# Two chained recurrences: the order of the input loads and of the sums of x is changed

### What does this kernel compute?

```python
xw = einsum('ntd,dh->nth', x, Wx) + b              # layer 0
h0[t] = tanh(xw[t] + h0[t-1] @ Wh)
z = x + h0
gate = sigmoid(h1[t-1] @ Wh1.T + z[t] @ Wz1.T + b1)   # layer 1, W = [Wh1, Wz1]
h1[t] = tanh(h1[t-1] * (1 - alpha) + gate * z[t])
out = z + h1
```

### What does the change do?

The loads are cut anew: x of 7, 0 and 1 come with the second load, wh is alone in the third, x of 2 to 4 are the fourth. SyncE issues the last three loads when the second has landed. TensorE multiplies x of 0 and 1 ahead of the first recurrence product, x of 2 between the two recurrence products, and x of 3 and 4 ahead of step 0; the biases of these sums are added ahead of the gates, and ScalarE and TensorE wait for other counts of them. The spread of layer 1's bias is made earlier, and one seed of layer 1 is written by VectorE where ScalarE wrote it.

```diff
-LOADS = (("vectors", "x5", "x6", "wx0"), ("x7", "wx1"), ("x0", "wh0", "wh1"), ("x1", "x2", "x3", "x4"), ("w1z0", "w1z1"), ("w1h0", "w1h1"))
+LOADS = (("vectors", "x5", "x6", "wx0"), ("x7", "x0", "x1", "wx1"), ("wh0", "wh1"), ("x2", "x3", "x4"), ("w1z0", "w1z1"), ("w1h0", "w1h1"))
...
-        x_banks = {6: acc0[0], 7: acc0[1], 0: acc1[1][:, 0, :], 1: acc1[0][:, 0, :], 3: acc1[1][:, 0, :]}
+        x_banks = {6: acc0[0], 7: acc0[1], 0: acc1[1][:, 0, :], 2: acc1[1][:, 1, :], 3: acc1[0][:, 0, :]}
...
             for i in range(len(LOADS)):
+                if i == 3:
+                    sp.wait_ge(loaded[1], DMA_INC)
                 sp.dma_start(parts[i][:, :], loads[i]).then_inc(loaded[i], DMA_INC)
...
             multiply_x(7)
+            multiply_x_pair(0, x01)
             pe.wait_ge(loaded[2], DMA_INC)
             pe.wait_ge(xw_ready, 1)
             recur0(-2, 0)
-            multiply_x(0)
+            pe.wait_ge(loaded[3], DMA_INC)
+            multiply_x(2)
             pe.wait_ge(xw_ready, 3)
             recur0(-1, NC)
-            pe.wait_ge(loaded[3], DMA_INC)
-            multiply_x_pair(1, x12)
+            multiply_x_pair(3, x34)
             pe.wait_ge(h0_fed, 1)
             recur0(0)
             pe.wait_ge(loaded[4], DMA_INC)
             for t in range(1, BEGUN + 1):
                 pe.wait_ge(z_ready, t)
-                if t == 3:
-                    pe.wait_ge(xw_ready, 6)
                 multiply_z(t - 2, alone=True)
-                if t == 2:
-                    pe.wait_ge(gate_ready, gates(-1))
-                    multiply_x_pair(3, x34)
                 pe.wait_ge(h0_fed, t + 1)
                 recur0(t)
...
             act.wait_ge(h0_fed, 1)
-            act.wait_ge(xw_ready, 5)
             seed0(1)
...
                     act.wait_ge(h0_fed, t + 2)
-                    if t == 1:
-                        act.wait_ge(xw_ready, 6)
+                    if t < 2:
+                        act.wait_ge(xw_ready, 5 + t)
                     seed0(t + 2)
-                if t == BEGUN - 2:
-                    act.wait_ge(bias1_spread, 1)
-                    act.wait_ge(gate_ready, gates(FULL - 2))
-                    seed1(FULL)
+            act.wait_ge(bias1_spread, 1)
             act.wait_ge(gate_ready, gates(FULL - 1))
             seed1(FULL + 1)
...
+            nc.vector.tensor_copy(bias1[:, :, :], bias1_cols.unsqueeze(2).broadcast_to([P, NC, CHUNKS])).then_inc(bias1_spread, 1)
             add_bias0(6, 1, 2)
             dve.wait_ge(half0_ready, NC)
             add_bias0(5, 1, 3)
             add_bias0(7, 1, 4)
-            add_bias0(0, 1, 5)
+            add_bias0(0, 2, 5)
+            add_bias0(2, 1, 6)
             dve.wait_ge(h0_fed, 1)
             add_z(-1)
-            nc.vector.tensor_copy(bias1[:, :, :], bias1_cols.unsqueeze(2).broadcast_to([P, NC, CHUNKS])).then_inc(bias1_spread, 1)
-            add_bias0(1, 2, 6)
+            add_bias0(3, 2, 7)
...
-                    if u == 0:
-                        add_bias0(3, 2, 7)
+                    if u == FULL - 2:
+                        seed1(FULL)
```

More of the change, by code:

```diff
@@ L72, in two_recurrences @@
         x_cols = [halves_of(f"x{k}") for k in range(STEPS)]
-        x12, x34 = (parts[3][:, i * NC * CHUNKS:(i + 2) * NC * CHUNKS].rearrange("p (k c r) -> p k c r", k=2, c=NC) for i in (0, 2))
+        x01, x34 = (part[:, NC * CHUNKS:3 * NC * CHUNKS].rearrange("p (k c r) -> p k c r", k=2, c=NC) for part in (parts[1], parts[3]))
         wx_sb, wh_sb, w1z_sb, w1h_sb = ([halves_of(f"{name}{o}") for o in range(NC)] for name in ("wx", "wh", "w1z", "w1h"))
```

### Where does the old version spend its time?

How to read it: one execution, slowest core, us unless ns; L and a number is a source line. 1 busy time by engine, 2 the same in 40 slices (tenths; PEclk the granted TensorE clock), 3 DMA queues, 4 the chain that set the end, 5 groups by cost and what they waited for, 6 DMA issues and landing times.

```text
span 84.9 us, 4883 instructions; the slowest of 8 cores (83.6 to 84.9 us)
## 1 busy us (share of the span) xinstructions
PE 75.0 (88%) x2063; PEld 66.9 (79%) x2063; DVE 62.4 (74%) x332; ACT 63.9 (75%) x338; POOL 0.3 (0%) x5
## 2 busy tenths in 40 slices
PE   4993999999996999997899999699999969999971
PEld 2472988988996889987899889699899968999860
DVE  1102167779898877789877878978787987878892
ACT  6011655999986899989699899688999868888850
POOL 1000000000000000000000000000000000000000
PEclk9999999999999999999999999999999999999998
DMA  1968100000000000000000000000000000022012
GB/s 25 250 132 298 46 0 0 8 4 12 0 8 0 8 0 0 8 0 8 0 12 4 8 0 8 0 0 8 0 8 0 8 0 8 4 66 69 9 62 62
DMA packets 1606, 2.41 MB, mean 28 GB/s; under 512 B 176, under 2 KB 944, under 8 KB 1584
## 3 DMA queue, kind: packets, MB, share of 16 engines
q1 hardware_dynamic: 1584, 2.10, 8.9%
HBM read 1.58 MB, written 0.52 MB: 25 GB/s over the span
## 4 chain that ended last, share of the span: by engine, by line
ACT 38%; DVE 35%; PE 13%; DMA 8%; issue 4%; SPq 1%; ACTq 0%
DVE gated L545 14%; PE acc L263 13%; ACT h L494 10%; DMA part<-part_dram 8%; DVE mixed L550 8%; ACT gate L420 7%; ACT h L401 5%; ACT squares L428 5%; ACT acc L395 5%; DVE slopes L567 2%; ACT gate L418 2%; DVE z L541 2%; DVE moves L596 2%; DVE partly L582 1%; DVE sloped L587 1%
## 5 line engine op out<-in xcount | busy, mean ns | idle before, releaser
L263 PE MATMUL acc<-h,part 128*64 128x64 f32 x1280 | 47.7, 226 | 6.0 <-DVE h L599 2.6
L263 PEld LDWEIGHTS acc<-h,part 128*64 128x64 f32 x1280 | 41.8, 137 | 11.6 <-ACT h L494 5.1
L263 PE MATMUL acc<-z,part 128*64 128x64 f32 x672 | 26.9, 222 | 0.2 <-DVE xw L534 0.2
L263 PEld LDWEIGHTS acc<-z,part 128*64 128x64 f32 x672 | 23.3, 138 | 0.3 <-issue 0.3
L545 DVE TENSOR_TENSOR gated<-gate,z 128x64 f32<-128x64 f32 x80 | 14.7, 222 | 7.3 <-ACT gate L420 6.9
L420 ACT ACTIVATE gate<-acc 128x64 f32<-128x64 f32 x72 | 12.2, 222 | 3.7 <-PE acc L263 3.6
L494 ACT ACTIVATE h<-mixed 128x64 f32<-128x64 f32 x62 | 11.2, 223 | 3.9
L541 DVE TENSOR_TENSOR z<-part,h 128x128 f32<-128x128 f32 x42 | 12.0, 286 | 2.7 <-ACT h L401 1.7
L395 ACT ACTIVATE acc<-xw 128x128 f32<-128x128 f32 x42 | 12.1, 289 | 1.8 <-DVE xw L534 1.7
L550 DVE TENSOR_TENSOR mixed<-leaked,gated 128x64 f32<-128x64 f32 x72 | 13.0, 227 | 0.0
L570 DVE TENSOR_TENSOR leaked<-h,leak 128x128 f32<-128x128 f32 x36 | 10.5, 291 | 2.5 <-ACT h L436 0.3
(11 more groups left out here) (51 smaller groups left out, 34.2 us busy)
## 6 DMA issues: line engine op xcount, KB each, us to landing
part<-part_dram SPq DMA_DIRECT2D x3, 256.0 KB, 7.0
out_dram<-out_cols SPq DMA_DIRECT2D x3, 128.0 KB, 1.8
part<-part_dram SPq DMA_DIRECT2D x1, 320.0 KB, 6.6
part<-part_dram SPq DMA_DIRECT2D x1, 260.0 KB, 2.7
part<-part_dram SPq DMA_DIRECT2D x1, 192.0 KB, 3.2
out_dram<-out_cols SPq DMA_DIRECT2D x2, 64.0 KB, 1.6
```

What stands on the lines that cost most here:

```text
L263: last = nc.tensor.matmul(out[TILE * j:TILE * (j + 1)], w[o][:, c, TILE * j:TILE * (j + 1)], rows, start=start, stop=False, skip_group_che ...
```

### How long did it take before?

| what | us |
| --- | --- |
| time, median of 3 runs | 87.05 (86.59 to 87.35) |
| the profiled execution's own time | 86.97 |
| its span on the slowest core (core 3) | 84.9 |
| spans of cores 0 to 7 | 83.7, 84.4, 83.9, 84.9, 83.6, 84.3, 84.4, 84.6 |
| busy on core 3: TensorE, VectorE, ScalarE | 75.0, 62.4, 63.9 |

### What was expected?

The start, a chain of small steps paced by ScalarE, shifts the end; the slowest core gains 1.7 us, but core 0 bounds the span: 84.9 to about 83.4, 1.5 us less, so 85.5 us, range 84.8 to 86.4.

### Did it help?

New time over old: 1.0104, so slower.

The changed kernel takes 87.88 us (median of 4 runs, 87.82 to 87.95) against 86.98 us before (median of 4): 1.0104 of the time, 95% interval 1.0058 to 1.015. It is about 1% slower. A few executions, one of 17 of the kernel before among them (89.48 us, cores 2 and 3 at a mean clock of 0.829 and 0.826), show cores at a lower clock and a longer time than the rest of their kernel, and the ratios leave these out. The profiled execution took 87.90 us; its spans are 85.0 to 85.8 us on the eight cores, where before they were 83.6 to 84.9.

What follows compares the result with a forecast made beforehand.

Steps and rivals of the forecast that it cites:

- From 20 us on nothing changes, so the start shifts the end one for one.: After the chain of small steps in the first 19 us: any time won at the start shortens the whole kernel equally.
- The pause as pure waste: TensorE's 1.45 us wait for wh on the slowest core, until 8.32 us: a 0.86 us double product of x goes in.
- The gain at the start: First 19 us, slowest core: recurrence about 0.6 us earlier, tanh about 0.3, joint steps 0.7, seed on VectorE perhaps 0.1.
- the sum of 1.7 us: Slowest core's total forecast gain: earlier recurrence, ScalarE's wait gone, shorter joint steps and a seed moved to VectorE.
- first recurrence product: TensorE after the load with wh, slowest core: starts about 0.6 us earlier, near 7.7 us.
- The two joint steps: Products from 12.17 to 15.30 us, without double product and wait for its sum: 3.13 us become about 2.4, gain 0.7.
- One premise: Loads at the start: the change takes 768 KB of other loads out of wh's way.
- The bound by the slowest core: Core 0, wh in time: double product costs 0.86 us against 1.1 won, 83.7 becomes about 83.4 us, bounding the span.
- The load of x2 to x4 as the way to the slower side: 192 KB queued behind wh: expected near 8.1 us; landing near 9.8 on the worst core would give about 87.3 us.

### Why was the prediction wrong?

The prediction was 85.5 us, 1.5 us less than before; the kernel came out 0.9 us slower. The main cause is TensorE's granted clock: it falls from 1.0 to 0.81 at about 11 us and stays there, and the 65.9 us from the first full step (the first with recurrences of both layers) to the end become 68.1. The clock falls because the change puts work on real data into the pause in which TensorE of most cores had waited for wh.

- **"From 20 us on nothing changes, so the start shifts the end one for one."** This is the step that failed. No instruction changed there, but the clock did: mean weight load 154 ns instead of 137, and 3.3% fewer matmuls in the 60 us from 19 to 79 us. The loss is only 3.3% for a clock 19% lower: before, ScalarE and VectorE made up 73% of the chain that ended last and TensorE 13%, so slack of TensorE's took up most of it, and then TensorE became the bound (62% of that chain).
- **The pause as pure waste.** The forecast took the 1.45 us that TensorE stood idle on the slowest core as time to be filled for nothing. Such pauses, taken over all cores, were what kept the clock. With a pause put back into the changed kernel on every core, the clock was 0.997 to 1.0 in the profiled execution and the time 87.17 us; with the pause filled by unused products in the kernel before, without any of the change, the clock fell to 0.81 and the time rose to 90.49 us; with the same products on zeros it kept 0.994 to 1.0 and took 87.89 us. The cause is therefore shown from both sides for the kernel as a whole, and the data count, not busy time alone. For a single core it is not so simple: core 0 of the kernel before did not wait for wh and kept full speed.
- **The gain at the start.** The mechanism was right, and so was the sum of 1.7 us for core 3, the slowest before: its first full step came 1.71 us earlier (17.25 instead of 18.96), its first recurrence product 0.63 us earlier (7.69 instead of 8.32, forecast 0.6). That the sum is met so closely is in part luck, since the first full step differs from core to core by 1.3 us before and 0.8 us after, and core 3 was already at 0.81 of its clock in the joint steps. Slowest core against slowest core, which is now core 1, 1.30 us were won: there TensorE worked through, wh was not waited for, and its first products took longer than elsewhere (the first recurrence product at 8.14 us, on the others at 7.32 to 7.81). The two joint steps took 2.30 us, forecast 2.4, even at the lower clock; with the pause back and the clock at 1.0 three such steps took 3.23 us instead of 3.45. One premise was miscounted: the change holds back 704 KB from wh's way, not 768, for x of 1 now goes ahead of wh.
- **The bound by the slowest core.** A span of about 83.4 us was forecast, with the core whose wh was in time as the bound. Where a pair of cores kept its clock, the changed kernel ran 83.1 to 83.8 us, about as forecast. No execution in which all eight cores kept it was seen, so the forecast time itself is not shown for a clock that stays up.
- **The load of x2 to x4 as the way to the slower side.** The forecast's strongest way to be wrong was that TensorE would wait for this load. On the slowest core it landed 2.6 us after its issue, and TensorE waited for it on no core. The way to the slower side was another: a fall of the clock, which the forecast neither named nor gave a chance, although the page printed the clock.

The Trainium skill has a rule on this in "TensorE: Matmul & The Clock Gate", section "Seeing it yourself": a peak-current limiter takes the whole die to 13/16 of the clock once three of its cores run dense matmuls, holds it while the load lasts, and is not tripped by operands of zeros. The trace agrees with the level (0.81), with the hold (0.81 up to 79 us) and with the zeros (0.994 to 1.0). It differs in one point: the page has the whole die slowed, while here pairs of cores went separately, with cores 4 and 5 at 1.000 and cores 6 and 7, on the same die, at 0.837 and 0.836 in one execution of the change with the hold on its last three loads left out.

Open: how long or how deep a pause must be to keep the clock, and what decides which pair of cores loses it. It is not the pair's own pauses alone: in that execution core 3 worked through, core 2 beside it paused 0.19 us, and both kept 1.0, while core 7 paused 0.36 us and fell to 0.836 together with core 6. That the products' current is the quantity at work is not measured; the runs show only that these products cost no clock when their operands are zeros.

### What carries over to other kernels?

Before a gap on TensorE is filled in a kernel that runs on all cores, read the granted clock and ask whether the gap is what keeps it: here a change that filled such a gap, 1.45 us on the slowest core, won 1.3 us at the start and lost 2.2 us over the rest. Look at all cores, for one core's gaps do not tell what its own clock will do. When a change makes one stage denser, compare stages whose code did not change as well; a shift in their mean instruction times points at the clock, and a run with the gap put back, or filled with zeros, decides it. When some cores keep the clock and others lose it in the same execution, their spans give the price of the clock directly.

### What did the runs show of the hardware that was not expected?

- With TensorE at work without a pause from 4.8 us on, on seven of the eight cores, the granted clock of all eight fell from 1.0 to 0.81 between 9.9 and 11.1 us, to a value between its levels of 2.4 and 1.2 GHz, and it did not come back: 0.81 from 19 to 79 us, though TensorE then still paused now and then (57.89 us busy of 60 on the slowest core).
- The fall to 0.81 went by pairs of cores, not by dies: mean clocks of 0.837 and 0.836 on cores 6 and 7, 1.000 on cores 4 and 5 beside them. A smaller loss did not go by pairs: in one execution with the pause put back cores 2 and 5 stood at 0.979 and 0.980, their neighbours 3 and 4 at 1.0.
- Two unused double products in the pause cost the clock on real data and left it on zeros: 90.49 against 87.89 us for the same 32 matmuls.
